# Cross attention's mask moved from two matmuls on the scores into the context, with a 122nd column of the probabilities that takes the surplus off

## The chip, the cores and the metric

One core of one Trainium2 chip. The time is that of the device for one execution, in microseconds (us). A core has TensorE (PE, with its weight loads listed apart as PEld), VectorE (DVE), ScalarE (ACT), GpSimd (POOL) and SyncE (SP), which issues most DMA transfers. Each runs its own list of instructions in order and waits on semaphores for the others.

## The reference

A decoder layer over 64 sequences of 128 tokens, width 128. The change concerns its second part, cross attention with 16 heads of 64 over 120 context rows of width 96, in front of which stands one learned null key and value:

```python
kv = context @ Wkv
k, v = jnp.split(kv, 2, axis=-1)
...
k = jnp.concatenate([nk, k], axis=2)
v = jnp.concatenate([nv, v], axis=2)
...
sim = jnp.einsum('bhid,bhjd->bhij', q, k)
full_mask = jnp.pad(mask, ((0, 0), (1, 0)), constant_values=True)
sim = jnp.where(full_mask[:, None, None, :], sim, max_neg)
attn = jax.nn.softmax(sim.astype(jnp.float32), axis=-1).astype(sim.dtype)
out = jnp.einsum('bhij,bhjd->bhid', attn, v)
```

Ahead of it stands causal self attention, behind it a mixture of 8 experts with two chosen for each token; every part has a residual and a layer norm.

## The kernel before

The first three quarters of the time are one software pipeline over the 64 sequences, in 16 groups of four (`group(g)`, with steps k = 0 to 3; groups 2 to 14 are a hardware loop). Every engine's list is written out by hand, and the order in it is fixed.

In step k the sequence c = 4g + k gets its scores; the sequence before it (p) gets its probabilities transposed and multiplied with V, and its output projected; the one before that (q) its norm. Heads go in two halves of eight. For each half:

- PE computes scores in `ps_scores`. First `mask_scores` (L1299) writes the mask: one bf16 matmul of 484 columns on each half of the array's rows (`sel` picks the sequence's row of `mask_b`, which is 0 or a huge negative number). Then `score` (L1304) adds eight f32 products of 121 columns, four on each half of the rows; column 120 of `kT` is the null key. The profile lists an f32 matmul twice, so as x16.
- DVE takes the maximum of every head's row (`top`, L957) and subtracts it (`shifted`, L960).
- ACT takes the exponential into `P` (`exp_half`, L700).
- DVE sums each row (`total`, L967) and inverts the sum (`rec`); POOL multiplies (`norm_probs`, L528, `P` in place).
- PE transposes eight heads (`turn_probs`, L1216, `ps_turned<-ident,P`), ACT copies them to `PT`, PE multiplies with V (`weigh`, L1318), ACT copies the result to `OT`, PE applies Wout (`combine`, L1332), and DVE, ACT and POOL do the norm.

Woven in are the next group's parts: `self_S` (L1235) and `self_PV` of self attention, and in step 3 the projection of all four sequences' keys and queries (`project`, 16 parts of three matmuls each, L1220 to L1222; each part's result is copied by ACT to `kT` or `qT`). The context comes in transposed as `ctxT`, 96 rows by 4 x 120; POOL splits it in step 3 into `ctxT_hi` and `ctxT_lo` (L458, L461), and writes `sel` for the next group (`select`, L467). V of each sequence (`ps_values`, L1220 to L1222) is projected in its step, and waits until ACT has taken `OT` out of the same banks. In step 0 POOL also writes routed rows for the experts (L534), once DVE has their slots.

Behind the groups follow 40 tiles of the experts, 512 rows each, and the last norm. In front of them weights are split, with PE waiting for the first self attention.

Of the kernel before, what the change touches and what calls it, by code (L numbers as in the profile page):

```python
# [30 lines left out]
F32 = mybir.dt.float32  # L31
# [65 lines left out]
def decoder(nc, x, xT_in, ctxT_in, mask, wqT_s, wkT_s, wv_s, g_norm, null_kv, wq_c, wkv, wout, g_out, wgT_in, w1, w2, out):  # L97
    with ExitStack() as stack:
# [11 lines left out]
        ys_d = nc.dram_tensor("result_rows", [TOKENS * K2, D], F32, kind="Internal").ap()  # L110
        ys_by_token = ys_d.rearrange("(t b j) d -> t b j d", t=T, j=K2)
# [14 lines left out]
        ident_b = sb("ident_b", [128, B], BF16)  # L126
        mask_b = sb("mask_b", [128, KEYS], BF16)
        sel = sb("sel", [128, GB, T], BF16)
        null_k = sb("null_k", [128, 1])
# [3 lines left out]
        wk_hi, wk_lo = sb("wk_hi", [C, H * E], F32R), sb("wk_lo", [C, H * E], F32R)  # L133
# [5 lines left out]
        mask_u8 = sb("mask_u8", [128, S2], U8)  # L139
        mask_f = sb("mask_f", [128, S2])  # L140
# [20 lines left out]
        ctxT = sb("ctxT", [C, GB, S2])  # L161
        ctxT_hi, ctxT_lo = sb("ctxT_hi", [C, GB, S2], F32R), sb("ctxT_lo", [C, GB, S2], F32R)
# [5 lines left out]
        P = [sb(f"P{i}", [T, H, KEYS]) for i in range(2)]  # L168
# [27 lines left out]
        for name in """self_in small_in causal_set wq_in wk_in wv_in wout_in ffn_in mask_in ident_set unused_set rows_set token_no zero_set consts setup_qk setup_done  # L196
                       mask_set mask_lower null_set wq_scaled wq_his wq_split wk_his wk_split wv_split ctx_hi_set sel_set
# [12 lines left out]
        with ExitStack() as early:  # L210
            def eb(name, shape, dt=F32):
                return early.enter_context(nc.sbuf_tensor(name, shape, dt))

            wqT_a, wkT_a = eb("wqT_a", [D, D]), eb("wkT_a", [D, D])
            wq_f, wk_f, wv_f = eb("wq_f", [D, H * E]), eb("wk_f", [C, H * E]), eb("wv_f", [C, H * E])
# [90 lines left out]
        def _(sp):  # L306
# [4 lines left out]
            sp.dma_start(ctxT[:].rearrange("p b j -> p (b j)"), ctxT_in[0]).then_inc(s["ctx_in"], 16)  # L311
            sp.dma_start(wk_f[:], wkv[:, 0:H * E]).then_inc(s["wk_in"], 16)
# [3 lines left out]
            for half in range(2):  # L316
                sp.dma_start(mask_u8[B * half:B * (half + 1), :], mask).then_inc(s["mask_in"], 16)
                sp.dma_start(null_k[E * half:E * (half + 1), :], null_kv[0].rearrange("(e o) -> e o", o=1)).then_inc(s["mask_in"], 16)
# [33 lines left out]
            def load_ctx(g):  # L352

                sp.wait_ge(s["ctxT_split"], g)
                sp.dma_start(ctxT[:].rearrange("p b j -> p (b j)"), flat_of(ctxT_in, g)).then_inc(s["ctx_in"], 16)

            load_ctx(1)
# [89 lines left out]
        def _(pool):  # L447
            chain = Chain(pool, s["pool_chain"])
            chain.link(pool.memset(ident[:], 0.0))
# [3 lines left out]

            def split_ctx(g):

                pool.wait_ge(s["ctx_in"], g * 16 + 16)
# [6 lines left out]
            def select(g):  # L463

                alone(pool)
                of = ident_b[:, g * GB:(g + 1) * GB] if isinstance(g, int) else ident_b[:, bass.ds(g * GB, GB)]
                pool.tensor_copy(sel[:], of.unsqueeze(2).broadcast_to([128, GB, T])).then_inc(s["sel_set"], 1)  # L467
# [4 lines left out]
            chain.link(pool.memset(neg_half[:], -0.5))  # L472
            chain.link(pool.memset(mask_b[:], 0.0))
            chain.link(pool.memset(ident_b[:], 0.0))
            for half in range(2):
                chain.link(pool.affine_select(out=ident_b[:], in_=ident_b[:], pattern=[[-1, B]], compare_op=ALU.not_equal,
                                              fill=1.0, base=-B * half, channel_multiplier=1))
# [172 lines left out]
        def _(act):  # L650
# [69 lines left out]
            def group(g):  # L720
                for k in range(GB):
# [15 lines left out]
                    if c:  # L737
                        ahead = isinstance(g, int) and g == 0 and k == 0
                        if ahead:
                            exp_half(cnt, k, 0)  # L740
# [885 lines left out]
```

## Time and profile before

| | |
|---|---|
| time, median of 3 runs | 1257.78 us (1257.41 to 1258.81) |
| the profiled execution | 1254.79 us, of which the span from first to last instruction is 1252.7 us |
| groups of attention | from about 32 to 941 us of the span, some 58.1 us a group |
| experts and last norm | from about 960 us on |
| granted TensorE clock over the span | 0.971 |

A row of the timeline has its start and its length in us, the engine, the line, the operation, output<-input and the shapes; xN means N instructions merged in the row. In brackets stands the idle time of the engine ahead of it and what ended it. Matmul lengths overlap, so the pace of PE is read from start to start.

### The profile page before, as it was taken

To read this page: it belongs to the slowest core of one execution; us is meant where nothing else is said; L and a number is where in the kernel's file an instruction comes from. 1 tells how busy PE (TensorE), PEld (TensorE's weight loads), DVE (VectorE), ACT (ScalarE), POOL (GpSimd) and SP (SyncE) were. 2 spreads that over 40 slices of the span, in tenths; PEclk is the share of its full clock that TensorE was granted. 3 is DMA by queue.
4 is the path that set the end of the run, shared out by engine and by line. 5 is a ranking of instruction groups with operands and counts; after the bars stand their busy time and mean duration, and the time that the engine had idled before them with its cause. 6 is when DMAs were issued, how large, how long until landed. Compare 5 with 4: busy or idle time off the path is not lost.

```text
span 1252.7 us, 28507 instructions
## 1 busy us (share of the span) xinstructions
PE 1160.2 (93%) x9890; PEld 981.1 (78%) x9890; DVE 915.7 (73%) x2026; ACT 732.4 (58%) x1262; POOL 727.9 (58%) x819
## 2 busy tenths in 40 slices
PE   6999999999999999999999999999998899999910
PEld 5778888888888888888888888888885588888810
DVE  3777787868687777878787868777786377776747
ACT  4666766676666666676767666666654233333317
POOL 4333464647464655556464747465565367777755
PEclk8999999999999999999999999999998999999965
DMA  6660210101010100101010101010001223332348
GB/s 227 240 182 21 80 40 13 41 17 35 13 35 17 31 25 23 35 13 38 14 40 17 35 13 35 17 31 17 9 23 32 69 80 103 96 93 80 95 133 287
DMA packets 62186, 76.61 MB, mean 61 GB/s; under 512 B 8538, under 2 KB 44387, under 8 KB 62144
## 3 DMA queue, kind: packets, MB, share of 16 engines
q1 hardware_dynamic: 52928, 59.06, 15.4%
q0 software_dynamic: 9216, 17.01, 4.1%
q8 instruction: 25, 0.41, 0.1%
q14 instruction: 17, 0.14, 0.0%
HBM read 35.73 MB, written 42.39 MB: 62 GB/s over the span
## 4 chain that ended last, share of the span: by engine, by line
PE 68%; DVE 12%; issue 8%; POOL 5%; ACT 3%; DMA 3%; POOLq 0%; SPq 0%; DVEq 0%; ACTq 0%
PE ps_work L1332 8%; PE ps_turned L1216 8%; PE ps_values L1318 8%; PE ps_scores L1304 7%; POOL result_rows L624 4%; PE ps_values L1220 4%; PE ps_work L1220 3%; PE ps_values L1221 3%; PE ps_values L1222 3%; PE ps_work L1222 3%; PE ps_work L1221 3%; PE ps_scores L1562 2%; PE ps_turned L1220 2%; PE ps_scores L1299 2%; PE ps_turned L1221 2%
## 5 line engine op out<-in xcount | busy, mean ns | idle before, releaser
L528 POOL TENSOR_TENSOR P<-P,rec 128x968 f32<-128x968 f32 x128 | 233.3, 1823 | 153.4 <-DVE rec L969 150.9
L957 DVE TENSOR_REDUCE top<-ps_scores 128x8 f32<-128x968 f32 x128 | 148.0, 1156 | 94.5 <-PE ps_scores L1304 92.8
L624 POOL DMA_INDIRECT result_rows<-kT,qT x160 | 157.0, 981 | 70.5 <-issue 47.4
L700 ACT ACTIVATE P<-shifted,rn 128x968 f32<-128x968 f32 x128 | 140.6, 1098 | 73.8 <-DVE shifted L960 73.8
L534 POOL DMA_INDIRECT routed_rows<-routed,slot x120 | 122.7, 1022 | 89.3 <-DVE slot L1012 55.8
L967 DVE TENSOR_REDUCE total<-P 128x8 f32<-128x968 f32 x128 | 148.1, 1157 | 29.1 <-ACT P L700 25.5
L960 DVE TENSOR_TENSOR shifted<-ps_scores,top 128x968 f32<-128x968 f32 x128 | 149.3, 1166 | 5.5
L1318 PE MATMUL ps_values<-PT,V 121*64 121x128 f32 x2048 | 144.0, 280 | 5.6 <-ACT PT L652 5.4
L1216 PE MATMUL ps_turned<-ident,P 128*121 128x128 f32 x1024 | 143.8, 283 | 1.4 <-POOL P L528 1.4
L652 ACT ACTIVATE PT<-ps_turned 121x1024 f32<-121x1024 f32 x128 | 130.4, 1019 | 17.7 <-PE ps_turned L1216 15.9
L1216 PEld LDWEIGHTS ps_turned<-ident,P 128*121 128x121 f32 x1024 | 121.6, 183 | 21.9 <-issue 18.5
L1304 PEld LDWEIGHTS ps_scores<-kT,qT 64*128 64x128 f32 x2048 | 135.5, 188 | 2.1
L1304 PE MATMUL ps_scores<-kT,qT 64*128 64x121 f32 x2048 | 134.2, 270 | 0.0
L1318 PEld LDWEIGHTS ps_values<-PT,V 121*64 121x64 f32 x2048 | 109.3, 137 | 29.4 <-issue 10.0
L1332 PEld LDWEIGHTS ps_work<-wout_sb,OT 128*128 128x128 f32 x1024 | 125.7, 194 | 6.8 <-ACT OT L652 1.1
L1332 PE MATMUL ps_work<-wout_sb,OT 128*128 128x128 f32 x1024 | 126.6, 277 | 0.7 <-ACT OT L652 0.7
L652 ACT ACTIVATE V<-ps_values 120x1024 f32<-120x1024 f32 x64 | 65.5, 1024 | 79.2 <-PE ps_values L1222 79.2
L498 POOL TENSOR_SCALAR lne_o<-sq_o 128x1 f32<-128x1 f32 x64 | 12.1, 189 | 153.8 <-ACT squares L718 152.3
L842 ACT ACTIVATE qT<-ps_values 128x1024 f32<-128x1024 f32 x40 | 41.1, 1028 | 98.3 <-PE ps_values L1222 98.3
L652 ACT ACTIVATE OT<-ps_values 128x512 f32<-128x512 f32 x128 | 75.3, 588 | 32.8 <-PE ps_values L1318 32.7
L1562 PE MATMUL ps_scores<-w_e,kT 128*128 128x128 f32 x640 | 77.9, 275 | 0.9 <-DVE kT L1157 0.9
L1562 PEld LDWEIGHTS ps_scores<-w_e,kT 128*128 128x128 f32 x640 | 74.6, 192 | 1.2 <-DVE kT L1157 1.1
(237 smaller groups left out, 2381.9 us busy)
## 6 DMA issues: line engine op xcount, KB each, us to landing
routed_rows<-unused SPq DMA_DIRECT2D x20, 524.0 KB, 6.8
qT<-routed_rows SPq DMA_DIRECT2D x40, 262.0 KB, 2.7
qT<-result_rows SPq DMA_DIRECT2D x16, 512.0 KB, 4.7
xT<-in_xT_dram SPq DMA_DIRECT2D x16, 256.0 KB, 2.6
x_raw<-in_x_dram SPq DMA_DIRECT2D x16, 256.0 KB, 2.8
result_rows<-zeros SPq DMA_DIRECT2D x8, 512.0 KB, 6.5
result_rows<-x SPq DMA_DIRECT2D x16, 256.0 KB, 2.3
out_dram<-P SPq DMA_DIRECT2D x16, 256.0 KB, 3.9
```

The source lines that it names most:

```text
L528: pool.tensor_tensor(part, part, rec[half][:].unsqueeze(2).broadcast_to([T, HH, KEYS]), ALU.mult).then_inc(s["probs_normed"], 1)
L624: pool.indirect_dma_start(out=ys_d, out_offset=bass.IndirectOffsetOnAxis(ap=xg[u % RING][:, r, D:D + 1].bitcast(I32), axis=0), in_=yg[u % ...
L652: return nc.scalar.activation(dst, src, ACT.Copy, **kw)
L700: nc.scalar.activation(P[k % 2][:, HH * half:HH * (half + 1), :].rearrange("p h j -> p (h j)"), shifted[half][:].rearrange("p b h j -> p ( ...
L957: chain.link(v.tensor_reduce(top[:], scores, AX_X, ALU.max))
L960: v.tensor_tensor(shifted[half][:], scores, top[:].unsqueeze(3).broadcast_to([T, 2, HB, KEYS]), ALU.subtract).then_inc(s["shifted_done"], 1)
L967: chain.link(v.tensor_reduce(total[half][:], part, AX_X, ALU.add))
L1216: return nc.tensor.transpose(dst, src, ident[:rows, :rows])
L1304: last = mm(ps_s[:, b, KEYS * i:KEYS * (i + 1)], qT[E * b:E * (b + 1), HB * half + i, k, :], kT[E * b:E * (b + 1), HB * half + i, k, :], s ...
L1318: last = mm(ps_v[E * (i % 2):E * (i % 2 + 1), half, T * (i // 2):T * (i // 2 + 1)], V[par][:, HH * half + i, :], PT[:, HB * (i % 2) + i // ...
L1332: last = mm(ps_w[:, W, 0:D], OT[:, j, :], wout_sb[:, j, :], start=(j == 0), stop=(j == 7))
L1562: last = mm(ps_s[:, u % 2, D * r:D * (r + 1)], hid[u % 2][:, j, 128 * r:128 * (r + 1)], w2_e[e][:, j, :], start=(j == 0), stop=(j == 1))
```

## The change

Masked context rows are no longer kept out of the softmax by a huge negative score. `ctxT` gets a 97th row and a 121st column for each sequence. POOL multiplies the 96 context rows by `valid` (1 or 0 for each key), and the 97th row holds `hidden` (1 where the key is masked, and 1 in the null column); the matching 97th row of `wk_f` is the null key. So the projection gives every masked key, and column 120, as the null key, and `kT` needs no column written apart. In the softmax each masked key then counts like the null key. `P` becomes 122 wide: ACT writes column 121 as column 120 times minus the number of masked keys, and DVE's sum over 122 columns takes the surplus off. The masked columns themselves multiply V rows that POOL's product has made zero, so only the divisor needs the correction. `mask_scores`, `select`, `sel`, `mask_b` and `ident_b` are gone.

POOL's new multiplication (`mask_ctx`) stands in step 0, one group ahead, behind that step's `norm_probs`. Each group's load of the context is three DMAs in place of one: the context (as rows of 480 bytes instead of 1920), `valid` broadcast to 96 partitions, and the `hidden` row; the last two come from a copy of the mask that the kernel writes to DRAM at its start. The first group's mask is loaded by itself.

```diff
-        ctxT = sb("ctxT", [C, GB, S2])
-        ctxT_hi, ctxT_lo = sb("ctxT_hi", [C, GB, S2], F32R), sb("ctxT_lo", [C, GB, S2], F32R)
+        ctxT = sb("ctxT", [C + 1, GB, KEYS])
+        ctxT_hi, ctxT_lo = sb("ctxT_hi", [C + 1, GB, KEYS], F32R), sb("ctxT_lo", [C + 1, GB, KEYS], F32R)
...
-        P = [sb(f"P{i}", [T, H, KEYS]) for i in range(2)]
+        P = [sb(f"P{i}", [T, H, KEYS + 1]) for i in range(2)]
...
+            sp.dma_start(mask_first[:], mask[0:GB].rearrange("(o b) j -> o (b j)", o=1).broadcast_to([C + 1, GB * S2])).then_inc(s["first_mask_in"], 16)
+            sp.wait_ge(s["null_col_set"], 1)
+            sp.dma_start(ctxT[:C, :, 0:S2], ctxT_in[0].rearrange("p (b j) -> p b j", b=GB)).then_inc(s["ctx_in"], 16)
+            sp.dma_start(wk_f[:C], wkv[:, 0:H * E]).then_inc(s["wk_in"], 16)
+            sp.dma_start(wk_f[C:C + 1].rearrange("o (h e) -> o h e", h=H),
+                         null_kv[0:1, :].unsqueeze(1).broadcast_to([1, H, E])).then_inc(s["wk_in"], 16)
...
+            def mask_ctx(g):
+
+                if isinstance(g, int) and g == 0:
+                    pool.wait_ge(s["first_mask_set"], 2)
+                pool.wait_ge(s["ctx_in"], g * 48 + 16)
+                alone(pool)
+                pool.tensor_tensor(ctxT[:C, :, 0:S2], ctxT[:C, :, 0:S2], valid[:], ALU.mult).then_inc(s["ctx_masked"], 1)
...
                     if k == 3 and more(g):
-                        pool.wait_ge(s["scores_done"], 2 * GB * (g + 1))
-                        select(g + 1)
                         self_scale(g + 1)
+                    if k == 0 and more(g):
+                        mask_ctx(g + 1)
...
-            def exp_half(cnt, k, half):
+            def exp_half(g, cnt, k, half):
 
                 act.wait_ge(s["shifted_done"], cnt + (half + 1))
-                nc.scalar.activation(P[k % 2][:, HH * half:HH * (half + 1), :].rearrange("p h j -> p (h j)"),
-                                     shifted[half][:].rearrange("p b h j -> p (b h j)"), ACT.Exp,
+                part = P[k % 2][:, HH * half:HH * (half + 1), :]
+                nc.scalar.activation(part[:, :, 0:KEYS], shifted[half][:].rearrange("p b h j -> p (b h) j"), ACT.Exp,
                                      scale=(rn1[:, 0, k:k + 1])).then_inc(s["probs_done"], 1)
+                act.wait_ge(s["hidden_counted"], g + 1)
+                act.wait_ge(s["probs_done"], cnt + (half + 1))
+                copy(part[:, :, KEYS], part[:, :, S2], scale=group_hidden[:, k:k + 1]).then_inc(s["excess_set"], 1)
...
             def sum_probs(m, par, half):
 
-                dve.wait_ge(s["probs_done"], m)
+                dve.wait_ge(s["excess_set"], m)
...
-            def mask_scores(k):
-
-                for b in range(2):
-                    mm(ps_s[:, b, 0:HB * KEYS].rearrange("p (i j) -> p i j", i=HB), sel[E * b:E * (b + 1), k, :],
-                       mask_b[E * b:E * (b + 1), :].unsqueeze(1).broadcast_to([E, HB, KEYS]), start=True, stop=False)
-
             def score(k, half, i):
                 for b in range(2):
                     last = mm(ps_s[:, b, KEYS * i:KEYS * (i + 1)], qT[E * b:E * (b + 1), HB * half + i, k, :],
-                              kT[E * b:E * (b + 1), HB * half + i, k, :], start=False, stop=(i == HB - 1))
+                              kT[E * b:E * (b + 1), HB * half + i, k, :], start=True, stop=True)
```

How the lists of instructions stand. On PE, in step 1 of a group, from `combine` (L1332) to the scores of step 2, before:

```order
L1332 MATMUL ps_work<-wout_sb,OT 128x128 x8
L1235 MATMUL ps_work<-xT,sA 128x128 x4
L1318 MATMUL ps_values<-PT,V 64x128 x8
L1216 MATMUL ps_turned<-ident,P 121x128 x8
L1299 MATMUL ps_scores<-mask_b,sel 128x484 x2
L1304 MATMUL ps_scores<-kT,qT 128x121 x8
L1216 MATMUL ps_work<-ident,sP 128x128 x4
L1318 MATMUL ps_values<-PT,V 64x128 x8
L1216 MATMUL ps_turned<-ident,P 121x128 x8
L1299 MATMUL ps_scores<-mask_b,sel 128x484 x2
L1304 MATMUL ps_scores<-kT,qT 128x121 x8
```

and with the change:

```order
L1361 MATMUL ps_work<-wout_sb,OT 128x128 x8
L1268 MATMUL ps_work<-xT,sA 128x128 x4
L1347 MATMUL ps_values<-PT,V 64x128 x8
L1249 MATMUL ps_turned<-ident,P 121x128 x8
L1333 MATMUL ps_scores<-kT,qT 128x121 x8
L1249 MATMUL ps_work<-ident,sP 128x128 x4
L1347 MATMUL ps_values<-PT,V 64x128 x8
L1249 MATMUL ps_turned<-ident,P 121x128 x8
L1333 MATMUL ps_scores<-kT,qT 128x121 x8
```

The mask's pair is gone from each of the 128 halves, and the scores' first matmul stands directly behind the transposes; nothing else moved. On ACT, from the second exponential of step 1 to `OT` of step 2, before:

```order
L700 ACTIVATE P<-shifted,rn 128x968
L652 ACTIVATE OT<-ps_values 128x512
L652 ACTIVATE PT<-ps_turned 121x1024
L652 ACTIVATE V<-ps_values 120x1024
L700 ACTIVATE P<-shifted,rn 128x968
L718 ACTIVATE squares,sq_o<-ps_work 128x128
L652 ACTIVATE OT<-ps_values 128x512
```

and with the change:

```order
L718 ACTIVATE P<-shifted,rn 128x8x121
L669 ACTIVATE P<-P,group_hidden 128x8
L669 ACTIVATE OT<-ps_values 128x512
L669 ACTIVATE PT<-ps_turned 121x1024
L669 ACTIVATE V<-ps_values 120x1024
L718 ACTIVATE P<-shifted,rn 128x8x121
L669 ACTIVATE P<-P,group_hidden 128x8
L738 ACTIVATE squares,sq_o<-ps_work 128x128
L669 ACTIVATE OT<-ps_values 128x512
```

Each exponential has got a small copy behind it, in front of the copy of `OT` or the squares. On POOL, in step 0 of the hardware loop, with the change:

```order
L516 TENSOR_TENSOR rs_o<-lne_o,neg_half 128x1
L542 REGISTER_ALU
L545 TENSOR_TENSOR P<-P,rec 128x8x121
L477 ISA
L479 TENSOR_TENSOR ctxT<-ctxT,valid 96x4x120
L578 REGISTER_ALU
L551 DMA routed_rows<-routed,slot 20480x131 x2
```

The product `ctxT<-ctxT,valid` stands between the normalisation and the two scatters, which followed each other before; in step 3 the copy `sel<-ident_b` is gone.

## Rows read from the trace of the kernel before

**Rows 1.** The head of the page.

```profile
span 1252.7 us, 28507 instructions
```

**Rows 2.** Busy time of each engine in one stretch of 60 us in mid-run.

```profile
540.00:600.00 60.00, 59.65 (x547) 50.54 (x546) 46.63 (x101) 40.29 (x70) 35.39 (x39) 1.00 0.09 25
```

**Rows 3.** Groups of instructions by line: the mask's matmuls.

```profile
L1299 PE MATMUL ps_scores<-mask_b,sel 64*128 64x484 bf16 x256 | 48.7, 376 | 3.0 <-DVE shifted L960 2.0 <-ACT qT L652 0.9
```

**Rows 4.** Timeline: transposes, one mask pair, and the scores' weights and matmuls.

```profile
516.75 1.14 PE L1216 MATMUL ps_turned<-ident,P 128*121 128x128 f32 x8
...
517.82 0.38 PE L1299 MATMUL ps_scores<-mask_b,sel 64*128 64x484 bf16 x2
517.82 1.07 PEld L1304 LDWEIGHTS ps_scores<-kT,qT 64*128 64x128 f32 x16
518.03 1.05 PE L1304 MATMUL ps_scores<-kT,qT 64*128 64x121 f32 x16
```

**Rows 5.** Timeline: V's projection, directly behind scores.

```profile
507.24 0.18 PEld L1220 LDWEIGHTS ps_values<-wv_hi,ctxT_hi 96*120 96x120 f32 x1
507.24 0.49 PE L1220 MATMUL ps_values<-wv_hi,ctxT_hi 96*120 96x512 f32 x1
...
507.57 0.40 PE L1221 MATMUL ps_values<-wv_hi,ctxT_lo 96*120 96x512 f32 x1
...
507.81 0.39 PE L1222 MATMUL ps_values<-wv_lo,ctxT_hi 96*120 96x512 f32 x1
```

**Rows 6.** Timeline: from self attention's scores in step 1 to V of step 2.

```profile
511.60 0.69 DVE L893 TENSOR_TENSOR sS<-ps_work,causal 128x512 f32<-128x512 f32 x1 [0.60 <-PE ps_work L1235]
...
512.93 1.15 DVE L967 TENSOR_REDUCE total<-P 128x8 f32<-128x968 f32 x1
...
514.50 1.80 POOL L528 TENSOR_TENSOR P<-P,rec 128x968 f32<-128x968 f32 x1 [2.07 <-DVE rec L969]
...
515.15 1.17 DVE L957 TENSOR_REDUCE top<-ps_scores 128x8 f32<-128x968 f32 x1
...
517.55 1.10 ACT L700 ACTIVATE P<-shifted,rn 128x968 f32<-128x968 f32 x1 [1.38 <-DVE shifted L960]
...
518.56 0.58 ACT L652 ACTIVATE OT<-ps_values 128x512 f32<-128x512 f32 x1
...
519.19 0.49 PE L1220 MATMUL ps_values<-wv_hi,ctxT_hi 96*120 96x512 f32 x1
```

**Rows 7.** Timeline: from the scores of step 2 to the products with V in step 3.

```profile
526.85 1.17 DVE L957 TENSOR_REDUCE top<-ps_scores 128x8 f32<-128x968 f32 x1 [0.79 <-PE ps_scores L1304]
...
529.25 1.10 ACT L700 ACTIVATE P<-shifted,rn 128x968 f32<-128x968 f32 x1 [1.23 <-DVE shifted L960]
...
530.38 1.16 DVE L967 TENSOR_REDUCE total<-P 128x8 f32<-128x968 f32 x1
...
535.33 1.10 ACT L700 ACTIVATE P<-shifted,rn 128x968 f32<-128x968 f32 x1 [1.13 <-DVE shifted L960]
...
537.07 1.02 ACT L652 ACTIVATE PT<-ps_turned 121x1024 f32<-121x1024 f32 x1
...
538.73 0.66 PE L1318 MATMUL ps_values<-PT,V 121*64 121x128 f32 x8
```

**Rows 8.** Timeline: a small operation of ACT, and POOL waiting for its own result.

```profile
535.89 1.22 POOL L461 TENSOR_TENSOR ctxT_lo<-ctxT,ctxT_hi 96x480 fp32r<-96x480 f32 x1 [0.18 <-POOL ctxT_hi L458]
...
551.67 0.19 ACT L652 ACTIVATE rn<-rn 128x4 f32<-128x4 f32 x1
```

**Rows 9.** Timeline: POOL's first scatter of a group.

```profile
506.88 1.08 POOL L534 DMA_INDIRECT routed_rows<-routed,slot  x1 [4.18 <-DVE slot L1012]
```

**Rows 10.** Timeline: the first microseconds, key weights and self attention.

```profile
9.16 1.06 ACT L652 ACTIVATE wk_hi<-wk_f 96x1024 fp32r<-96x1024 f32 x1 [7.08 <-DMA wk_f<-in_cross_Wkv_dram]
...
15.29 0.63 PE L1216 MATMUL ps_work<-ident,sP 128*128 128x128 f32 x4 [1.41 <-ACT sP L663]
```

**Rows 11.** Timeline: the end of the groups.

```profile
951.55 1.69 PE L1318 MATMUL ps_values<-PT,V 121*64 121x128 f32 x16 [1.42 <-ACT PT L652]
```

More of the change, by code:

```diff
@@ L315, in _, with load_masks @@
             sp.dma_start(x_raw[:], x[0:GB].rearrange("b t d -> t b d")).then_inc(s["x_in"], 16)
-            for half in range(2):
-                sp.dma_start(mask_u8[B * half:B * (half + 1), :], mask).then_inc(s["mask_in"], 16)
-                sp.dma_start(null_k[E * half:E * (half + 1), :], null_kv[0].rearrange("(e o) -> e o", o=1)).then_inc(s["mask_in"], 16)
+            sp.dma_start(mask_u8[:], mask).then_inc(s["mask_in"], 16)
+            def load_masks(g):
+                rows = slice(g * GB, (g + 1) * GB) if isinstance(g, int) else bass.ds(g * GB, GB)
+                sp.dma_start(valid[:].rearrange("p b j -> p (b j)"),
+                             valid_d[rows].rearrange("(o b) j -> o (b j)", o=1).broadcast_to([C, GB * S2])).then_inc(s["ctx_in"], 16)
+                sp.dma_start(ctxT[C:C + 1, :, 0:S2], hidden_d[rows].rearrange("(o b) j -> o b j", o=1)).then_inc(s["ctx_in"], 16)
             sp.dma_start(wv_f[:], wkv[:, H * E:2 * H * E]).then_inc(s["wv_in"], 16)
@@ L471, in _ @@
                                fill=MASKED, base=0, channel_multiplier=1).then_inc(s["causal_set"], 1)
[L472 to L477, printed above, removed]
             chain.link(pool.memset(zeros[:], 0.0))
             pool.memset(unused[:], 0.0).then_inc(s["zero_set"], 1)
+            mask_ctx(0)
             split_ctx(0)
-            select(0)
             for t in (before, ones_b):
@@ L743, in group @@
                         if not ahead:
-                            exp_half(cnt, k, 0)
+                            exp_half(g, cnt, k, 0)
                     if q:
@@ L1065, in group @@
                         sum_probs(cnt, (k + 1) % 2, 1)
+                    if k == 0 and c:
+                        count_hidden(g)
                     if k == 3 and more(g):
@@ L1311, in turn_probs @@
                 for i in range(HH):
-                    last = turn(ps_t[:KEYS, i // HB, T * (i % HB):T * (i % HB + 1)], P[par][:, HH * half + i, :])
+                    last = turn(ps_t[:KEYS, i // HB, T * (i % HB):T * (i % HB + 1)], P[par][:, HH * half + i, 0:KEYS])
                 last.then_inc(s["PT_done"], 1)
```

81 lines of the change are left out of this document (45 added, 36 removed).

## The prediction

> **What bounds the kernel now.** I read the busy times by stretch first: in mid-run PE is busy 59.65 of 60 us at the full clock, DVE 46.63, ACT 40.29, POOL 35.39 [rows 2]. So the groups look bound by PE, and the experts behind them are not touched. The groups by line then tell how much of PE the change takes away: 256 matmuls of the mask, 128 pairs, 48.7 us as a sum [rows 3]. That sum is not the prize, since matmul lengths overlap; it has to be read from start to start in the timeline. And "busy" hides waits of some tenths, so last I followed the timeline of one group of the loop through all engines and looked for places where PE arrives just behind, or just ahead of, the chain scores, maximum, subtraction, exponential, sum, normalisation. There are two: from self attention's scores in step 1 to V of step 2 [rows 6], and from the scores of step 2 to the products with V in step 3 [rows 7].
>
> **What a mask pair is worth on PE (m).** The two matmuls lie on different halves of the rows and run together. The pair starts at 517.82 and the scores' first matmul at 518.03: 0.21 us [rows 4]. But the scores' first weights begin to load with the pair, also at 517.82, and are hidden by it. With the pair gone they stand behind the transposes, which use the full array. What such a first load costs is seen where V's projection follows scores: its load and its matmul are listed at the same moment, 507.24, and the next matmul starts 0.33 us later, against 0.24 for the one after it; 0.09 us is not hidden [rows 5]. I take m = 0.21 - 0.09 = 0.12 us. The bounds are 0.03 (the whole load of 0.18 us shows [rows 5]) and 0.21 (nothing of it shows).
>
> The page "TensorEngine Tiling (Array Packing)" of the Trainium skill, Key Properties, says that a change of the tiling mode has to drain the array. By that rule the scores' load can't run ahead of the transposes, as the load at 507.24 didn't behind the scores: the trace agrees, and m = 0.12 rather than 0.21; 128 pairs are then worth at most 15.4 us where 0.21 would make it 27.
>
> **What the copy of column 121 costs (e).** It is an ACT operation on 8 elements a partition; the nearest one, on 4, takes 0.19 us [rows 8]; I take 0.20. ACT normally begins an operation about 0.09 us before the last has ended: the exponential of 517.55 + 1.10 = 518.65 is followed by `OT` at 518.56 [rows 6]. The copy waits for the exponential's own result instead, 0.03 us as DVE does (529.25 + 1.10 = 530.35, sum at 530.38 [rows 7]), so what comes next on ACT moves by 0.09 + 0.03 + 0.20 - 0.09 = 0.23, and DVE's sum by as much, plus 0.01 for a row of 122 in place of 121 (8 more of 968 elements in 1.16 us). I take e = 0.25. Below: 0.20. Above: an engine that waits for itself can take 0.18 us, as POOL does [rows 8], which makes e = 0.39.
>
> **One group, place by place** (negative is earlier, all against the group's start in step 0):
> - Step 0 second half and step 1 first half are paced by PE: -2m = -0.24.
> - Step 1 to 2. Self attention's scores end, DVE masks them at 511.60, and then has to do the sum at 512.93 and the maximum at 515.15; the exponential at 517.55 and `OT` at 518.56 follow, and V starts at 519.19 [rows 6]. No gap is left in this chain, and PE waited 0.29 us for it. The two mask pairs that lie in it (step 1 second half, step 2 first half) buy nothing, and the copy behind the exponential of 517.55 lengthens it by e. The other copy of step 1 is hidden, since the exponential ends 2 us before DVE comes to its sum. V of step 2: -0.24 + 0.25 = +0.01. What is queued behind that copy on ACT is `OT`, and PE waits for `OT`.
> - Step 2 second half: -m, now -0.11.
> - Step 2 to 3. The chain from the maximum at 526.85 over the exponential, the sum at 530.38, four `bn_stats`, the next maximum and subtraction, the exponential at 535.33 to `PT` ends at 537.07 + 1.02 = 538.09, and PE uses `PT` at 538.73 [rows 7]. The slack is 0.64, some 0.60 after the signal. Two copies lie in the chain, 2e = 0.50, so 0.10 is left, where two mask pairs would give 0.24. Now -0.21.
> - Step 0 first half: -m, -0.33.
> - The key projection has 484 columns for 480 in 24 matmuls. 484 columns take 0.21 us [rows 4], so four take 0.0017 us: +0.04.
>
> A group: -0.29 us; 15 passages from group to group: -4.4 us.
>
> **What is hidden.** POOL's product is like `ctxT_lo`, 1.22 us [rows 8]. It stands ahead of the scatter, for which POOL waits 4.18 us [rows 9]; its inputs were requested in step 3 of the group before, some 20 us earlier. Without that cover it would delay the next `norm_probs` by 1.2 us. The removed `sel` copy was off the path. The normalisation in the chain's side arm ends at 514.50 + 1.80 = 516.30, its user is the transpose of 516.75 [rows 4], so 0.4 us of slack; it stays as it is, unless rows of 122 slow POOL. The 16 small counts on DVE stand ahead of its maximum of step 0, where it waits for PE's scores through the whole projection.
>
> **Start and end.** At the start the key weights' transfer has one more transfer ahead of it and a small one beside it. ACT waits 7.08 us for it, everything on DVE behind it shifts, and PE's first transposes already wait 1.41 us for that chain [rows 10]. Six transfers are landed by 9.16 us, so one more of like size would be 1.5 us, and this one is small: I take +0.6, bounds 0 and 2. POOL's first product and the later masks are not later than what PE waits for. At the end PE waits for the last halves' chain, 1.42 us for `PT` [rows 11], so both last copies count: +0.5.
>
> Sum: -4.4 + 0.6 + 0.5 = -3.3 us. The profiled execution has a span of 1252.7 [rows 1] and took 1254.79, so it would take 1251.5; that execution is 3.0 under the median of the three runs, so against the median, 1257.78 - 3.3 = 1254.5 us.
>
> **The rivals.**
> 1. *The load is hidden after all* (m = 0.21): per group -0.42 + 0.25 = -0.17, -0.38, -0.48, -0.69, with the projection -0.65; times 15 and with start and end -8.7: 1249.1. For it: in the stream of equal matmuls the loads do run ahead. Against it: [rows 5]. Chance 0.18. The page "TensorE: Matmul & The Clock Gate" of the Trainium skill, Architectural detail, would have it so: TensorE's queue pulls weight loads ahead of running matmuls.
> 2. *No chain binds, PE paces all*: 128 x 0.12 = 15.4 less 0.6 for the projection and 1.1: 1244.1. For it 59.65 of 60 us; against it the 0.29 us of waiting in every group and the missing gaps of [rows 6]. Chance 0.08.
> 3. *Slower: ACT's wait for its own exponential* is as dear as POOL's, e = 0.39. Then +0.15 at V of step 2, +0.03, +0.21 at the end of the second chain (0.60 - 0.78 = -0.18), +0.09, +0.13; times 15 +1.9, start and end 0.6 + 0.8: 1261.1. A group changes by 3e - 1.04, so the whole is even at e = 0.32 and shows as slower from e = 0.38. With m = 0.03 and e = 0.25 it comes to +2.8, 1260.6, by the same working. Chance of the two 0.17.
> 4. *The start costs 2 to 3 us*, because the context comes in pieces of 480 bytes and the first key weights late: 1256 to 1257. Chance 0.13.
>
> The likeliest, as summed: 0.44, itself 1252.5 to 1256.5.
>
> **How the numbers follow.** 0.2% is 2.5 us, about what a measurement of this kernel can tell from no change; so faster means under 1255.3. Of the likeliest case a good half lies under it (0.27 of 0.44), with rivals 1 and 2 that is 0.53, which I cut to 0.50, as the likeliest's sum stands so near the bound. Slower is most of rival 3: 0.15. The rest, 0.35, is the same. The range from 1247 to 1261 leaves out rival 2 and the upper half of rival 3. The corner m = 0.21, e = 0.20 gives -0.80 a group, 1246.8; the corner m = 0.03, e = 0.39 gives some 1266.
>
> **What would show it.** Scores start 0.2 us behind the last transposes and their first matmuls are 0.09 further apart; in step 2 V waits for `OT` not 0.29 but about 0.29 + 0.24 + 0.25 = 0.8 us in place; the products with V in step 3 wait for `PT` where they had 0.6 us of slack; the copies take 0.20 us and start 0.03 after the exponential. PE's busy share falls though its work became less than the time did. The groups' period goes from 58.1 to 57.8 us. I am wrong if the waits for `OT` and `PT` stay as they are (then the gain is 14 us), if the copy starts later than 0.1 us behind the exponential, or if POOL's `norm_probs` gets longer than 1.8 us.

## The result and the profile after

The changed kernel is slower: median 1266.86 us (1265.93 to 1268.7, four executions) against 1257.6 us for the kernel before on the same chip (1256.14 to 1258.81, four). The medians are 9.3 us apart; the ratio, taken from the executions of both, is 1.0078 with a 95% interval of 1.0065 to 1.0092. The forecast was 1254.5, and the range ended at 1261.

The head of the page and the stretch in mid-run, as in [rows 1, 2]:

```profile
span 1264.9 us, 28310 instructions
```

```profile
540.00:600.00 60.00, 58.60 (x533) 49.73 (x533) 47.28 (x99) 41.55 (x77) 35.37 (x40) 1.00 0.10 28
```

PE is busy 58.60 us for 59.65 before: it waits more, though its work became less. The period can be read from two starts ten groups apart; first the kernel before, then the changed one (columns as in [rows 4]):

```profile
279.86 0.69 DVE L895 TENSOR_REDUCE s_nmax<-sS 128x4 f32<-128x512 f32 x1
...
861.06 0.69 DVE L895 TENSOR_REDUCE s_nmax<-sS 128x4 f32<-128x512 f32 x1
```

```profile
283.93 0.69 DVE L919 TENSOR_REDUCE s_nmax<-sS 128x4 f32<-128x512 f32 x1
...
869.59 0.69 DVE L919 TENSOR_REDUCE s_nmax<-sS 128x4 f32<-128x512 f32 x1
```

581.2 / 10 = 58.12 us and 585.66 / 10 = 58.57 us. A group lost 0.45 us where 0.29 was to be gained; fifteen passages make 6.8 of the 9.3 us.

PE at the place of [rows 4], with the mask's pair gone:

```profile
518.38 1.14 PE L1249 MATMUL ps_turned<-ident,P 128*121 128x128 f32 x8
519.45 0.97 PEld L1333 LDWEIGHTS ps_scores<-kT,qT 64*128 64x128 f32 x16
519.45 1.16 PE L1333 MATMUL ps_scores<-kT,qT 64*128 64x121 f32 x16
```

The scores start 1.07 us behind the start of the transposes, where the pair had started, but the list of scores takes 1.16 us instead of 1.05. So 0.11 of the pair's 0.21 us is lost again and 0.10 is left by these two rows; over the other halves a pair gives 0.11 (forecast: 0.12).

Now the place of [rows 6], from the exponential of step 1 to V of step 2:

```profile
523.52 1.10 ACT L718 ACTIVATE P<-shifted,rn 128x968 f32<-128x968 f32 x1 [1.48 <-DVE shifted L986]
...
524.71 0.31 ACT L669 ACTIVATE P<-P,group_hidden 128x8 f32<-128x8 f32 x1
524.93 0.58 ACT L669 ACTIVATE OT<-ps_values 128x512 f32<-128x512 f32 x1
525.05 1.17 DVE L998 TENSOR_REDUCE total<-P 128x8 f32<-128x976 f32 x1 [1.57 <-ACT P L669]
...
525.55 0.18 PEld L1253 LDWEIGHTS ps_values<-wv_hi,ctxT_hi 96*120 96x120 f32 x1 [0.91 <-ACT OT L669]
525.56 0.49 PE L1253 MATMUL ps_values<-wv_hi,ctxT_hi 96*120 96x512 f32 x1 [0.72 <-ACT OT L669]
```

The exponential ends at 524.62. The copy begins 0.09 later, not 0.03, and takes 0.31, not 0.20; `OT` starts 1.41 behind the exponential's start, where it was 1.01 [rows 6]. So e is 0.40. PE's wait for `OT` stands in two rows, that of the weight load and that of the matmul. The 0.29 us that the prediction goes by is the weight load's, in the kernel before:

```profile
519.19 0.18 PEld L1220 LDWEIGHTS ps_values<-wv_hi,ctxT_hi 96*120 96x120 f32 x1 [0.29 <-ACT OT L652]
```

Like with like it went from 0.29 to 0.91; the matmul's own is 0.72 and was 0.11. And the end of the second chain, step 3:

```profile
542.01 1.10 ACT L718 ACTIVATE P<-shifted,rn 128x968 f32<-128x968 f32 x1 [1.55 <-DVE shifted L986]
...
543.21 0.31 ACT L669 ACTIVATE P<-P,group_hidden 128x8 f32<-128x8 f32 x1
...
544.15 1.02 ACT L669 ACTIVATE PT<-ps_turned 121x1024 f32<-121x1024 f32 x1
...
545.23 0.66 PE L1347 MATMUL ps_values<-PT,V 121*64 121x128 f32 x8 [0.29 <-ACT PT L669]
```

PE's matmul now waits 0.29 us for `PT`, where it came 0.6 after the signal [rows 7]. What the prediction named as its sign of failure is there: a copy that starts later than the exponential's end by about 0.1. POOL is as forecast: its product is hidden ahead of the scatter, whose wait shrank from 4.18 [rows 9] to 2.82, and `norm_probs` did not get longer:

```profile
507.17 1.80 POOL L545 TENSOR_TENSOR P<-P,rec 128x968 f32<-128x968 f32 x1 [0.34 <-DVE rec L1000]
508.93 1.11 POOL L479 TENSOR_TENSOR ctxT<-ctxT,valid 96x480 f32<-96x480 f32 x1
512.86 1.08 POOL L551 DMA_INDIRECT routed_rows<-routed,slot  x1 [2.82 <-DVE slot L1043]
```

The start, beside [rows 10]:

```profile
7.87 0.41 DVE L901 CAST valid<-mask_first 96x480 f32<-96x480 uint8 x1 [7.87 <-DMA mask_first<-in_mask_dram]
...
8.83 0.28 DVE L908 TENSOR_SCALAR wqk<-ps_scores 128x128 f32<-128x128 f32 x1
```

```profile
9.17 2.07 PE L1260 MATMUL ps_work<-xT,wqk 128*128 128x512 f32 x2 [3.40 <-DVE wqk L908]
```

DVE stands at the first mask's transfer until 7.87 with the copy of self attention's weights behind it, and PE's first product of self attention waits 3.40 us for that. The first maximum of the pipeline comes at 35.61 us; before, it came at 33.60.

### The profile page after: what moved, and what is told of

Its sections match the earlier page's. It is cut to its first block, busy times and chain, and to the rows that moved or that the text cites. A ratio compares the mean times of both kernels' runs of the same rounds, so it can differ in the third digit from the quotient of the medians.

```text
span 1264.9 us, 28310 instructions
## 1 busy us (share of the span) xinstructions
PE 1151.2 (91%) x9635; PEld 965.9 (76%) x9635; DVE 929.5 (73%) x2046; ACT 764.3 (60%) x1390; POOL 736.3 (58%) x817
## 4 chain that ended last, share of the span: by engine, by line
PE 49%; DVE 21%; issue 11%; ACT 9%; POOL 6%; DMA 2%; POOLq 0%; DVEq 0%; SPq 0%; ACTq 0%
PE ps_work L1361 6%; POOL result_rows L641 6%; PE ps_scores L1333 5%; PE ps_values L1347 5%; PE ps_turned L1249 5%; DVE shifted L986 5%; DVE top L983 5%; ACT P L718 5%; DVE total L998 3%; PE ps_work L1253 3%; PE ps_values L1253 3%; PE ps_turned L1253 3%; PE ps_work L1255 2%; PE ps_work L1254 2%; PE ps_turned L1255 2%
## 5 line engine op out<-in xcount | busy, mean ns | idle before, releaser
L998 DVE TENSOR_REDUCE total<-P 128x8 f32<-128x976 f32 x128 | 149.4, 1167 | 52.5 <-ACT P L669 48.5
L1333 PE MATMUL ps_scores<-kT,qT 64*128 64x121 f32 x2048 | 148.0, 284 | 1.7 <-ACT qT L669 0.8
L1333 PEld LDWEIGHTS ps_scores<-kT,qT 64*128 64x128 f32 x2048 | 124.3, 187 | 18.8 <-DVE shifted L986 1.9
```

The source lines that it names most:

```text
L998: chain.link(v.tensor_reduce(total[half][:], part, AX_X, ALU.add))
L1333: last = mm(ps_s[:, b, KEYS * i:KEYS * (i + 1)], qT[E * b:E * (b + 1), HB * half + i, k, :], kT[E * b:E * (b + 1), HB * half + i, k, :], s ...
```

## The experiments

Each ratio is to the kernel before, run on the same chip. "Group" is the time from one `s_nmax` to the next, as most groups have it (in no_copy one group took 58.83, and in dve_surplus they are 57.91 or 57.98). `s_nmax` stands in step 1, behind the first two mask pairs of a group, and what follows says of V in step 2 and of the products in step 3 is counted from it. All kernels but those named "before" are the changed kernel with the edit shown.

| kernel | group, us | ratio (95% interval) |
|---|---|---|
| before | 58.12 | 1 |
| changed | 58.57 | 1.0078 (1.0065 to 1.0092) |
| before_no_mask | 57.51 | 0.9933 (0.9920 to 0.9946) |
| before_copy | 58.65 | 1.0076 (1.0063 to 1.0089) |
| no_copy | 57.81 | 0.9984 (0.9973 to 0.9996) |
| copy_plain | 58.27 | 1.0037 (1.0025 to 1.0049) |
| copy_free | 57.87 | 0.9985 (0.9972 to 0.9998) |
| no_mask_product | 58.56 | 1.0074 (1.0058 to 1.0089) |
| start_swapped | 58.57 | 1.0076 (1.0063 to 1.0089) |
| aligned | 58.53 | 1.0073 (1.0059 to 1.0087) |
| aligned_128 | 58.54 | 1.0077 (1.0063 to 1.0091) |
| before_one_more | 58.12 | 0.9997 (0.9987 to 1.0006) |
| one_more | 58.48 | 1.0065 (1.0046 to 1.0083) |
| dve_surplus | 57.92 | 0.9987 (0.9978 to 0.9997) |
| surplus_start | 57.90 | 0.9987 (0.9974 to 1.0000) |
| surplus_aligned | 57.83 | 0.9978 (0.9967 to 0.9989) |
| best | 57.82 | 0.9978 (0.9968 to 0.9988) |

**The two halves of the change alone.** No mask's matmuls in the kernel before:

```diff
-                        mask_scores(k)
-                              kT[...], start=False, stop=(i == HB - 1))
+                              kT[...], start=True, stop=True)
```

> The kernel before without the mask's matmuls and nothing else changed (masked keys take part in the softmax). With m = 0.11 and the first chain as read: -0.66 a group, 1247.7. If the chains bind less than read, up to 8 x 0.11 = -0.88: 1244.4. If the loads were hidden after all (m = 0.21): 1240 or less. If the waits for OT and PT take everything back: 1257.

Measured: -0.60 us a group, 8.4 us in all. Counted from `s_nmax`, V of step 2 starts where it did, so the two pairs inside the first chain buy nothing, as read (counted from the group's first maximum it starts 0.23 earlier, for the two pairs ahead of the chain). The other six are worth 0.11 each, less 0.05. m and the first chain are shown, and rivals 1 and 2 are out. The weight load's wait for `OT` rises from 0.29 to 0.40: one pair shows in it and not two.

The copy alone, in the kernel before:

```diff
+                act.wait_ge(s["probs_done"], cnt + (half + 1))
+                copy(part[:, :, KEYS], part[:, :, S2], scale=none[:, k:k + 1]).then_inc(s["excess_set"], 1)
...
-                dve.wait_ge(s["probs_done"], m)
+                dve.wait_ge(s["excess_set"], m)
```

> The kernel before with the copy alone: probabilities 122 wide, ScalarE writes column 121 as column 120 times zero behind each exponential, the sum takes 122 columns and waits for the copy. Theory A: +0.40 at V of step 2, 0.80 - 0.60 = +0.20 in the second chain, up to +0.18 in the projection: +0.60 to +0.78 a group, +9 to +12, and +0.8 at the end: 1267 to 1270. Rival B (e = 0.25): +0.25 a group and 0.5 at the end: 1262.

Measured: +0.53 us a group (+0.35 at V of step 2, +0.10 more at step 3, the rest in the projection and behind it), 9.6 us in all. The copy by itself costs as much as the whole change does.

**The copy taken away, and taken apart.**

```diff
-                copy(part[:, :, KEYS], part[:, :, S2], scale=group_hidden[:, k:k + 1]).then_inc(s["excess_set"], 1)
...
-                dve.wait_ge(s["excess_set"], m)
+                dve.wait_ge(s["probs_done"], m)
```

> The changed kernel without ScalarE's copy into the 122nd column; the sum runs over 121 columns, so the surplus of the masked keys is not taken off. Theory A (the copy, 0.40 us each with its wait, lies on both chains of a group): without it the chains have their old length, and of the mask pairs' 0.11 us only the two inside the first chain are lost: -0.22 at V of step 2, -0.33, -0.55, -0.66, with the projection's +0.04 -0.62 a group, times 15 = -9.3, and +2.3 for the start: some 1250.6, 16 under the changed kernel. Rival B (something else in the change is slow: rows of 122, GpSimd's product, the context's small pieces; the copy is worth 0.25): 1261 to 1263, 4 to 6 under the changed kernel.

Measured: 12 us under the changed kernel, not 16. The copy is worth 0.76 us a group: 0.40 at V of step 2, another 0.3 in the second chain (the products with V in step 3 start 0.72 earlier), the rest at the projection. That is more than the 0.53 above. It fits that PE comes 0.24 earlier to the products of step 3 without the mask's pairs (before_no_mask), so the second chain has less slack to hide a copy in. But against before_no_mask a group still has 0.30 us too much, which is neither copy nor mask: 0.10 at V of step 2, 0.05 in the key projection (0.04 was forecast for its 484 columns) and 0.15 in the query projection. These two are looked at below.

```diff
-                copy(part[:, :, KEYS], part[:, :, S2], scale=group_hidden[:, k:k + 1])
+                copy(part[:, :, KEYS], part[:, :, S2], scale=-40.0)
```

> The changed kernel with the copy's scale as a constant in the instruction (-40) instead of a value of each row; the surplus is therefore wrong. Theory E (the operand that holds the scale makes the copy 0.31 us long where copies on 4 elements take 0.19): the copy takes 0.20, 0.11 x 3 a group, 5 us under the changed kernel. Rival (its length comes from the strided columns or from the wait for the exponential): the copy stays at 0.31 and the time as it is.

```diff
-                act.wait_ge(s["probs_done"], cnt + (half + 1))
-                copy(part[:, :, KEYS], part[:, :, S2], scale=group_hidden[:, k:k + 1])
+                copy(part[:, :, KEYS], nothing[:])
```

> The changed kernel with the copy reading eight zeros instead of the probabilities' column 120, and so without its wait for the exponential's own result; nothing is taken off the sum. Theory F (most of the 0.40 us is the turnaround: the wait and the strided read behind one's own write): the copy begins 0.09 before the exponential's end and takes 0.20, so each costs 0.11 and not 0.40: group 0.29 x 3 shorter, 57.7 us, 13 under the changed kernel, 1254. Rival (the cost is an instruction of ScalarE as such, 0.31): it begins 0.09 earlier than the end and is 0.31 long, 0.22 each, 58.03 us, 8 under, 1259.

The groups by line, of the changed kernel, of copy_plain and of copy_free (busy time, mean ns, idle before):

```profile
L669 ACT ACTIVATE P<-P,group_hidden 128x8 f32<-128x8 f32 x128 | 39.7, 310 | 11.9
```

```profile
L669 ACT ACTIVATE P<-P 128x8 f32<-128x8 f32 x128 | 27.9, 218 | 11.8
```

```profile
L671 ACT ACTIVATE P<-nothing 128x8 f32<-128x8 f32 x128 | 25.8, 202 | 0.0
```

The operand that holds a scale for every row costs 0.09 us, reading strided columns in place of eight adjacent zeros 0.02, and the wait for its own exponential 11.8 / 128 = 0.09 of idle time plus the 0.09 by which ACT otherwise begins ahead of the end. V of step 2 stands at +0.50, +0.41 and +0.20 us against the kernel before, of which 0.10 isn't the copy's: e = 0.40, 0.31 and 0.10. By the ratios the wholes are some 5.2 and 11.7 us under the changed kernel; the first theory of each said 5 and 13. The page "ScalarE: Activation LUTs" of the Trainium skill, section "What ACT_TABLE_LOAD costs", states it: an ACTIVATE with immediate scale and bias has a fixed part of 186 ns, each pointer operand adds about 93 ns, and back-to-back ACTIVATEs overlap by about 93 ns. The traces agree: 202 ns for 8 elements with constants, 310 against 218 for the operand, and `OT` 0.09 us ahead of the exponential's end [rows 6].

**What is not the cause.**

```diff
-                pool.tensor_tensor(ctxT[:C, :, 0:S2], ctxT[:C, :, 0:S2], valid[:], ALU.mult).then_inc(s["ctx_masked"], 1)
+                    pool.memset(top_spare[:], 0.0).then_inc(s["ctx_masked"], 1)
```

> The changed kernel without GpSimd's product in the groups from the second on (a one-element fill stands in its place; the masked keys' rows of the context are then not zeroed). If the product is hidden behind the scatter's wait, as predicted: the same time as the changed kernel within 1 us and the period 58.57. Rival (it delays GpSimd's later work or VectorE beside it): up to 0.1 us a group shorter, 1.5 us under, and the 0.10 us in step 1 gone.

This takes the product out from the second group on. The period stays at 58.56: GpSimd's product costs the groups nothing.

```diff
+            v.tensor_scalar(wqk[:], ps_s[:, 1, 0:D], float(D) ** -0.5, None, ALU.mult).then_inc(s["setup_done"], 1)
             dve.wait_ge(s["first_mask_in"], 16)
             v.tensor_copy(valid[:]...)
             v.tensor_scalar(ctxT[C:C + 1, :, 0:S2], ...)
-            v.tensor_scalar(wqk[:], ps_s[:, 1, 0:D], float(D) ** -0.5, None, ALU.mult).then_inc(s["setup_done"], 1)
```

> The changed kernel with one move: VectorE's three instructions on the first group's mask (the wait for its transfer, the cast, the hidden row) stand behind the copy of wqk instead of at the head of VectorE's list. Theory C (the start's 2.3 us are VectorE standing at the mask's transfer with self attention's weights behind it): 1.5 to 2.0 under the changed kernel, 1265. Rival (the start's cost is the key weights, which come later by one transfer): 0.5 or less, 1266.4.

The first maximum comes at 34.44 us instead of 35.61, but the ratio is the same to 0.0002, so what it gives the whole is below what these runs resolve; the same pair further on (dve_surplus and surplus_start) agrees. Over the kernels with the changed start it came between 34.55 and 35.85, over those with the moved order between 34.4 and 34.9. Self attention's first product starts 3.0 us earlier, but then the reason that the prediction gave takes over. In this kernel ACT stands at the key weights until 9.83, 0.67 later than before, with `sA` behind them, and PE waits for `sA`:

```profile
6.16 2.08 PE L1260 MATMUL ps_work<-xT,wqk 128*128 128x512 f32 x2 [0.38 <-DVE wqk L904]
...
11.43 2.07 PE L1268 MATMUL ps_work<-xT,sA 128*128 128x128 f32 x8 [1.48 <-ACT sA L669]
```

```profile
9.83 1.06 ACT L669 ACTIVATE wk_hi<-wk_f 97x1024 fp32r<-97x1024 f32 x1 [7.75 <-DMA wk_f<-in_null_kv_dram]
10.79 0.58 ACT L669 ACTIVATE sA<-ps_work 128x512 f32<-128x512 f32 x1
```

Of the 2.0 us at the first maximum the move gives back 1.2; 0.8 stays.

**The 0.10 us in step 1.** Between the aggregation `mv` and the next maximum DVE loses 0.10 us in the changed kernel, with or without the copy, though the instructions there are the same as before. First try, the kernel before with one instruction more:

```diff
+                    if k == 0 and c:
+                        v.tensor_scalar(spare_out[:], spare[:, bass.ds(g * GB, GB)], 1.0, None, ALU.mult).then_inc(s["spare_done"], 1)
```

> The kernel before with one more instruction on VectorE in step 0, the same as the changed kernel's count of hidden keys (4 of 64 values picked by the group's number, written to a tile of its own that nothing reads), and no tile moved. Theory G (the 0.10 us by which VectorE's maximum in step 1 comes later in all changed kernels, with or without the copy, hangs on the added instruction in its list, not on the copy, the mask or GpSimd): the maximum comes 0.10 later behind the aggregation of step 1, period 58.12 to 58.22, 1.5 us slower. Rival (it comes from the context's product or the mask's transfers): no change, 58.12.

No change: an instruction more is not the cause as such, and the theory in that form falls. Second try, the changed kernel with one more behind `count_hidden`:

> The changed kernel with one more small instruction on VectorE in step 0, directly behind the count of hidden keys, where VectorE waits for scores anyway; it writes a tile that nothing reads. Theory G, second form (the 0.10 us behind the aggregation of step 1 come from where this place lies in VectorE's list, since every kernel with the changed kernel's list up to there has them and none with another list): the gap from the aggregation to the next entry falls from 0.12 to 0.03 us, V of step 2 comes 0.10 earlier, the group 58.47, 1.5 us under the changed kernel. Rival (the instructions at that place cause it, wherever they lie): 0.12 and 58.57 as in the changed kernel.

The two rows in the changed kernel, then in one_more:

```profile
520.91 0.18 DVE L1072 BATCH_NORM_AGGREGATE mv<-st_o 128x2 f32<-128x6 f32 x1 [0.15 <-DVE st_o L1070]
521.12 1.17 DVE L983 TENSOR_REDUCE top<-ps_scores 128x8 f32<-128x968 f32 x1
```

```profile
519.91 0.18 DVE L1073 BATCH_NORM_AGGREGATE mv<-st_o 128x2 f32<-128x6 f32 x1 [0.15 <-DVE st_o L1071]
520.02 1.17 DVE L984 TENSOR_REDUCE top<-ps_scores 128x8 f32<-128x968 f32 x1
```

From start to start 0.21 us becomes 0.11, as in the kernel before, and the group 0.09 shorter, with an instruction more. So the 0.10 hangs on where the place lies in DVE's list. one_more also brings a tile of 16 bytes, but moved tiles alone (aligned and aligned_128, below) leave the 0.10 where it is, and dve_surplus, which changes DVE's list and adds no tile, is rid of it. Why the place matters stays open; nothing in the records shows it.

**The query projection.** Its matmuls start 0.227 us apart before and 0.234 in the changed kernel. The tiles that they stream are `x1T_hi` and `x1T_lo`. Adding up the tiles ahead of them in the kernel, each rounded up to 32 bytes, gives where they begin in a partition, counted from the first tile: at 87104 and 89152 before (64 past a multiple of 128) and at 87264 and 89312 after (32 past a multiple of 64), because the new tiles lie in front of them. Edits that only leave bytes unused:

```diff
+        sb("pad_a", [128, 8])
         x1T_hi, x1T_lo = sb("x1T_hi", [D, GB, T], F32R), sb("x1T_lo", [D, GB, T], F32R)
+        sb("pad_b", [128, 8])
```

> The changed kernel with 32 bytes a partition left unused ahead of x1T and 32 behind it, so that x1T_hi and x1T_lo begin at a multiple of 64 bytes again, as before the change; no instruction is different. Theory D (the query projection's matmuls are 0.007 us further apart than before because the tiles they stream begin at 32 past a multiple of 64): their pace falls from 0.234 to 0.227 us, 0.16 us a group, 2.4 us under the changed kernel. Rival (the pace has another cause, such as where PE's instructions lie): no change in the pace or the time.

The pace fell to 0.233 only. With `pad_a` of 24 values:

> The changed kernel with 96 bytes a partition unused ahead of x1T and 32 behind it, so that x1T_hi and x1T_lo begin at 64 past a multiple of 128, where they begin in the kernel before (a multiple of 64 alone left the pace at 0.233). Theory D, second form: the query projection's pace falls from 0.234 to 0.227 us, 0.16 us a group, 2.4 us under the changed kernel. Rival (the place of x1T in the memory has nothing to do with it): the pace stays at 0.233 or 0.234.

The pace was 0.232 up to the last four matmuls, and 0.227 from there. In both kernels a wait of ACT's copies for the exponential and its copy falls into the projection (one gap of 0.26 us). That wait is not what holds the pace up: before_copy has it too (one gap of 0.247 us) and keeps 0.227 on both sides of it. before_copy says more: its new small tile lies ahead of `x1T` and moves it by 32 bytes, to 32 past a multiple of 64 as in the changed kernel, and the pace is still 0.227. So the place of `x1T` by itself does not set the pace. surplus_aligned, below, has the same unused bytes without the copy on ACT.

**VectorE takes the surplus off.**

```diff
+                chain.link(v.scalar_tensor_tensor(total[half][:], part[:, :, S2], group_hidden[:, k:k + 1], total[half][:],
+                                                  ALU.mult, ALU.add))
                 v.reciprocal(rec[half][:], total[half][:]).then_inc(s["totals_done"], 1)
```

> The changed kernel with the surplus taken off by VectorE: no copy on ScalarE; behind its sum over 121 columns VectorE adds column 120 times minus the number of masked keys to the total, one more instruction on 8 elements. Theory A (what costs is a dependent small operation on the chain, and the copy holds OT up as well): the new instruction costs 0.25 at V of step 2 and once in the second chain, where there is slack for it; group -0.06 to +0.04 against before, 58.06 to 58.16, and the whole 1258 to 1260, 7 to 9 under the changed kernel. Rival (VectorE is as tight as ScalarE, and the cost only moves): within 2 us of the changed kernel, 1266.

The copy on ACT is gone, and the sum in front of the new instruction runs over 121 columns.

Measured 1255.47 us, 0.9987: 11 us under the changed kernel, more than forecast. The first chain in its timeline:

```profile
513.20 1.15 DVE L995 TENSOR_REDUCE total<-P 128x8 f32<-128x968 f32 x1
...
514.38 0.23 DVE L996 SCALAR_TENSOR_TENSOR total<-P,group_hidden,total 128x8 f32<-128x8 f32 x1
...
514.64 0.20 DVE L999 RECIPROCAL rec<-total 128x8 f32<-128x8 f32 x1
...
518.07 1.10 ACT L718 ACTIVATE P<-shifted,rn 128x968 f32<-128x968 f32 x1 [1.63 <-DVE shifted L983]
...
519.08 0.58 ACT L669 ACTIVATE OT<-ps_values 128x512 f32<-128x512 f32 x1
```

The added instruction moves the reciprocal and what DVE does behind it by 0.26, and V of step 2 starts 0.25 later than before; but `OT` again starts ahead of the exponential's end, and the second chain has slack for its share. The 0.10 us of step 1 is gone here too.

> VectorE takes the surplus off (as in dve_surplus), and x1T begins at 64 past a multiple of 128; the start's order is that of the changed kernel. Theory D, second form (the place of x1T sets the pace of the query projection, where no wait falls into it): pace 0.227, group 57.8 instead of 57.92, about 1.5 us under dve_surplus. Rival (the order at the start brought it): 0.234 and 57.92.

> VectorE takes the surplus off, and its first-mask instructions stand behind the copy of wqk; x1T stays where the changed kernel has it. Theory C: first maximum of the pipeline at 34.4 instead of 35.6 us, 0.5 to 1.2 us under dve_surplus; the pace of the query projection stays 0.234 and the group 57.92. Rival: the start's order does nothing for the whole (0) and the pace is 0.227.

Two stretches of the query projection, dve_surplus and surplus_aligned:

```profile
547.89 0.40 PE L1252 MATMUL ps_work<-x1T_hi,wq_hi 128*128 128x512 f32 x1
...
548.13 0.40 PE L1253 MATMUL ps_work<-x1T_hi,wq_lo 128*128 128x512 f32 x1
...
548.37 0.39 PE L1254 MATMUL ps_work<-x1T_lo,wq_hi 128*128 128x512 f32 x1
...
548.60 0.39 PE L1252 MATMUL ps_turned<-x1T_hi,wq_hi 128*128 128x512 f32 x1
```

```profile
547.20 0.39 PE L1254 MATMUL ps_work<-x1T_hi,wq_hi 128*128 128x512 f32 x1
...
547.42 0.39 PE L1255 MATMUL ps_work<-x1T_hi,wq_lo 128*128 128x512 f32 x1
...
547.65 0.39 PE L1256 MATMUL ps_work<-x1T_lo,wq_hi 128*128 128x512 f32 x1
...
547.88 0.39 PE L1254 MATMUL ps_turned<-x1T_hi,wq_hi 128*128 128x512 f32 x1
```

0.71 us for three against 0.68. The two kernels differ in nothing but the unused bytes, and a group in 0.09 us: the query projection is 0.14 shorter and the key projection, whose `ctxT_hi` and `ctxT_lo` moved too, 0.05 longer. surplus_start, with the old place, stays at 0.234 and 57.90. So where the tiles lie changes the pace of matmuls that are otherwise the same. How is not shown: the bytes move `x1T` and all tiles behind it, before_copy has 0.227 with `x1T` at 32 past a multiple of 64, and aligned_128, with `x1T` where surplus_aligned has it, kept 0.232 through most of the projection. By the same adding up, every kernel with 0.227 throughout has `x1T_hi` and the weights `wq_hi` a multiple of 128 bytes apart (the kernel before, before_copy and surplus_aligned among them), and the others not, but for aligned_128; no run tests that by itself. All together:

> The changed kernel with the surplus taken off by VectorE (period 57.92), VectorE's first-mask instructions behind the copy of wqk (-0.6 at the start), and x1T begun at 64 past a multiple of 128. With theory D: 57.92 - 0.17 = 57.75 us a group, 1252 in all, 3.5 to 4.5 us under the kernel before. Without: 57.9 and 1255.

1253.05 us, 0.9978: 0.22% under the kernel before. surplus_aligned has the same ratio, so the order at the start adds nothing that shows. Of the 0.60 us a group that the mask's matmuls are worth, 0.30 is left: VectorE's instruction takes 0.25, and the rest lies in the wider key projection.

## Why the prediction was wrong

1. **m (a mask pair on PE), right.** 0.11 us against 0.12, and the first chain swallows two pairs, in the changed kernel and in before_no_mask. The rule of the page "TensorEngine Tiling (Array Packing)" of the Trainium skill, Key Properties, that a change of the tiling mode drains the array, goes with the 0.11 us by which the scores' list became longer.
2. **e (a copy on ACT with its wait), wrong: this is the step that failed.** It was taken as 0.25 and is 0.40. The length came from a copy whose scale is a constant (0.19 us [rows 8]), while the new one has a scale for each row (0.31); and ACT's wait for itself from DVE's wait for ACT (0.03), while it is 0.09. The bound of 0.39 was worked out, but for another reason (POOL's 0.18), and rival 3, with its companion m = 0.03, got 0.17. With e = 0.40 its formula 3e - 1.04 gives +0.16 us a group instead of -0.29. That is 0.45 of the 0.74 us by which the group missed. The price of the operand could be read from the kernel before. Two of its groups work on 128 elements, the first with constants and the second with one value for each row:

```profile
L718 ACT ACTIVATE squares<-ps_work 128x128 f32<-128x128 f32 x64 | 17.4, 272 | 10.7 <-DVE scaled L1026 7.4
...
L663 ACT ACTIVATE sP<-sS,s_nmax 128x128 f32<-128x128 f32 x64 | 24.7, 390 | 0.3 <-DVE s_nmax L895 0.3
```

They compute different functions of different tiles, so 0.12 us for the operand is only a hint, but it points to 0.3 for the copy and not to 0.2.
3. **The rest of the miss** is 0.10 us at a place in DVE's list and 0.15 us in the query projection. That goes with tiles that moved in memory: without the copy on ACT, unused bytes took 0.14 back (surplus_aligned), but in the changed kernel the same bytes took back only 0.03 (aligned_128), so there the reason is in part open. Neither was looked for: both lie in instructions that the change doesn't touch. They come to 0.25 us a group, 3.8 us in all, and even with e = 0.25 would have eaten nearly all of the forecast's 4.4. Added up from the runs, a group is -0.60 (no mask, before_no_mask), +0.76 (the copy) and +0.30 (the rest of no_copy, with 0.05 for the key projection), +0.46 against the measured +0.45.
4. **What waits for what, right.** V's weights in step 2 wait 0.91 us for `OT` (0.8 was said: two pairs and e = 0.25, where one pair, e = 0.40 and the 0.10 of step 1 came), PE waits for `PT` in step 3, PE's busy share fell. The waits were found in their places; the term was mis-sized.
5. **What is hidden, right.** POOL's product costs nothing in a group (no_mask_product), and an instruction like the count none in the kernel before (before_one_more).
6. **Start, +0.6 with bounds 0 and 2: at the upper bound in the changed kernel's trace** (the first maximum 2.0 us later; 0.9 to 2.3 over the kernels with this start). DVE's wait at the head of its list was not seen, and moving it gives back 1.2 (start_swapped). What stays is 0.8, 0.67 of it the later key weights (9.83 against 9.16), so the reason given was there and its size near. Rival 4's 2 us is reached, but not by the reasons that it named alone.
7. **The sum.** At the last maximum of the groups the profiled executions are 10.3 us apart: 2.0 up to the first maximum, 6.8 for fifteen passages, and 1.5 in the first and last groups, where the same terms count and were not told apart. From there to the last product with V it is 0.4 more, where the prediction had +0.5 for the end, but before_copy, with the same copies, shows -0.1, so that term is not shown. The spans are 12.2 us apart; the last 1.5 lie behind the groups, in instructions that the change does not touch.

## What to carry to other kernels

A small operation behind a large one on the same engine is priced by its own operands and its own wait: look in the trace for operations that have each, also of another size, and where one is missing, put the dear end into the middle. Before anything is put on the last hop of a chain, see what is queued behind it: on ScalarE it held up the sum and `OT` at once, on VectorE only the sum. A change that adds tiles moves others, and one that adds instructions shifts the lists; some tenths of a microsecond a group can come and go with that, in places the diff doesn't name, so compare the pace of untouched matmuls first.

## What the hardware showed unasked

- f32 matmuls of 128x512, back to back: 0.234 us apart in dve_surplus and 0.227 in surplus_aligned, which differ only in unused bytes between tiles. No rule for one tile's address comes out: before_copy has 0.227 with the streamed tile where the changed kernel, with 0.234, has it.
- A ScalarE operation on 8 elements: 0.20 us with constants, 0.22 when it reads strided columns, 0.31 with a scale for each row as well; 0.09 us of idle time for its own result, 0.18 us more than without that wait.
- 0.10 us between two VectorE instructions: there in the changed kernel, gone with one instruction more far ahead of them in the list (one_more); the kernel before, without the gap, did not get it from one more (before_one_more).
